# Values split by reading the upper halves of 32-bit floats in place, a key tile moved from VectorE to ScalarE, and a new order of work

### What is the reference?

```python
a_src = jnp.einsum('blhc,hc->bhl', xp, att_src[0])
a_dst = jnp.einsum('blhc,hc->bhl', xp, att_dst[0])
scores = leaky_relu(a_src[:, :, None, :] + a_dst[:, :, :, None], 0.2)
alpha = softmax(scores + mask[:, None, :, :], axis=-1)
out = jnp.einsum('bhij,bjhc->bihc', alpha, xp)          # layer 2
...
x = _layernorm(x + _L0_gnn_ref(x, adj, L0_gnn_a))
x = _layernorm(x + _L1_gnn_ref(x, adj, L1_gnn_a_0, ...))
x = _layernorm(x + _L2_gnn_ref(x, adj, ...))            # 4 heads of 32
x = _layernorm(x + _L3_gnn_ref(x, adj, adj, ...))       # 8 heads of 16, elu
```

### What does the change do?

A bf16 number is the upper half of a 32-bit float. The three parts now are the upper halves of the value, of the first rest and of the second rest, read in place with a step of two 16-bit elements; the casts are gone. The second rest gets a 32-bit room. Layers 2 and 3 each have their own `nkey`, `kbig`, `kneg` and `R`, the sums taken out of PSUM (`TTf`) have a room apart from the first rest, and the outputs lie in it. VectorE makes 2 key tiles per head instead of 3, ScalarE 6 instead of 5. The exponentials of a layer wait for the other layer's matmuls instead of its variance. The order of `together` is new on every engine; layer 2 and the first head of layer 3 are now in the part of the middle graph.

```diff
-OWN = {2: 3, 3: 3}
+OWN = {2: 2, 3: 2}
...
-        nkey = sb("nkey", [128, T, 8])
...
-        UVf = sb("UVf", [128, T * 272])
-        RSf = sb("RSf", [128, T * 272])
-        PCf = sb("PCf", [128, T * 3 * 272], BF16)
+        nkey = {l: sb(f"nkey{l}", [128, T, 8]) for l in (2, 3)}
...
+        PARTS = sb("parts", [128, 3 * T * 272])
+        UVf, RSf, LSf = (PARTS[:, n * T * 272:(n + 1) * T * 272] for n in range(3))
+        uppers = PARTS[:, :].bitcast(BF16).rearrange("p (n x w) -> p n x w", n=3, w=2)
...
-        TTf = RSf
-        O = UVf[:, 0:N].rearrange("p (t c) -> p t c", t=T)
+        TTf = sb("TTf", [128, T * 272])
+        O, OE = (TTf[:, :].rearrange("p (t x) -> p t x", t=T)[:, :, k * D:(k + 1) * D] for k in range(2))
...
-            pc = PCf[:, 0:T * H * NP * 2 * W].rearrange("p (t h n k) -> p t h n k", t=T, h=H, n=NP)
+            pc = uppers[:, :, 0:T * H * 2 * W, 1].rearrange("p n (t h k) -> p n t h k", t=T, h=H)
...
             def exponentials(L, b, general=False):
-                at_least(act, s23[5 - L.layer].var_ready, 2 * b if L.layer == 2 else 2 * b + 2)
+                    at_least(act, s23[5 - L.layer].o_ready, 2 * other_layer.H * at)
+                    at_least(act, s23[5 - L.layer].mv_ready, 3 * at)
...
-            def cast(L, b, n, k):
-                act.activation(pc[:, :, :, n, k * W:(k + 1) * W], whole, ACT.Copy)\
...
             def residue(L, b, k):
-                dve.wait_ge(s.cast1, 2 * b + 2 - k)
                 dve.tensor_tensor(rs[:, :, :, k * W:(k + 1) * W], uv[:, :, :, k, :],
-                                  pc[:, :, :, 0, k * W:(k + 1) * W], ALU.subtract)
+                                  pc[:, 0, :, :, k * W:(k + 1) * W], ALU.subtract)
...
             def last_part(L, b, k):
-                dve.wait_ge(s.cast2, 2 * b + 2 - k)
-                dve.tensor_tensor(pc[:, :, :, 2, k * W:(k + 1) * W], rs[:, :, :, k * W:(k + 1) * W],
-                                  pc[:, :, :, 1, k * W:(k + 1) * W], ALU.subtract)
+                dve.tensor_tensor(ls[:, :, :, k * W:(k + 1) * W], rs[:, :, :, k * W:(k + 1) * W],
+                                  pc[:, 1, :, :, k * W:(k + 1) * W], ALU.subtract)
...
             def mask_products(L, b, k):
-                            mm = pe.matmul(..., mask[:, j, ...], pc[:, j, :, n, W:2 * W], ...)
+                            mm = pe.matmul(..., mask[:, j, ...], pc[:, n, j, :, W:2 * W], ...)
...
             def products(L, b, h, q):
-                            mm = pe.matmul(room, G[:, h % 2, j, 128 * i:128 * i + 128],
-                                           pc[:, j, h, :, :].rearrange("p n k -> p (n k)"), ...)
+                            mm = pe.matmul(room.rearrange("p (n k) -> p n k", n=NP),
+                                           G[:, h % 2, j, 128 * i:128 * i + 128], pc[:, :, j, h, :], ...)
...
-                                mm = pe.matmul(room, G[...], pc[:, j, h, n, :], ...)
+                                mm = pe.matmul(room, G[...], pc[:, n, j, h, :], ...)
```

More of the change, by code:

```diff
@@ L474, in together @@
                 if middle:
+                    load_query(L2, middle[0], 1)
+                if ahead:
+                    load_edges(*ahead, 6)
+                if middle:
+                    load_query(L2, middle[0], 2)
                     load_query(L2, middle[0], 3)
                 if ahead:
-                    load_edges(*ahead, 6)
+                    load_edges(*ahead, 7)
+                if middle:
+                    load_query(L3, middle[0], 0)
+                    restore_blocks(middle[0])
+                    load_query(L3, middle[0], 1)
                 if behind:
                     store(*behind)
-                if ahead:
-                    load_edges(*ahead, 7)
+                if middle:
+                    load_query(L3, middle[0], 2)
+                    load_query(L3, middle[0], 3)
             def in_turn(k):
@@ L593, in combine @@
                 pool.wait_ge(s.combined, 3 * n + 1)
-                pool.tensor_tensor(own, own, R[:, :, h:h + 1].to_broadcast([128, T, W]), ALU.mult).then_inc(s.combined, 1)
+                pool.tensor_tensor(own, own, R[L.layer][:, :, h:h + 1].to_broadcast([128, T, W]), ALU.mult).then_inc(s.combined, 1)
                 pool.wait_ge(s.combined, 3 * n + 2)
@@ L655, in together @@
                     normal_half(behind[0], 0)
+                    root_half(L3, behind[0], 1)
+                    normal_half(behind[0], 1)
                 if ahead:
                     root(0, ahead[0], 0)
-                if behind:
-                    root_half(L3, behind[0], 1)
+                if middle:
+                    combine(L2, middle[0], 0)
+                    combine(L2, middle[0], 1)
+                    combine(L2, middle[0], 2)
                 if ahead:
+                    root(0, ahead[0], 1)
                     normal(0, ahead[0], 0)
-                    root(0, ahead[0], 1)
-                if behind:
-                    normal_half(behind[0], 1)
+                    normal(0, ahead[0], 1)
+                if middle:
+                    root_half(L2, middle[0], 0)
+                    root_half(L2, middle[0], 1)
                 if ahead:
                     root(0, ahead[0], 2)
-                    normal(0, ahead[0], 1)
+                    normal(0, ahead[0], 2)
+                    root(0, ahead[0], 3)
+                    normal(0, ahead[0], 3)
+                    root(0, ahead[0], 4)
+                    normal(0, ahead[0], 4)
+                    root(0, ahead[0], 5)
+                    normal(0, ahead[0], 5)
             def in_turn(k):
@@ L825, in steps @@
                     act.activation(G[:, h % 2, j, :], Q[n % NQ][:, :], ACT.Relu, scale=STEEP,
-                                   bias=kbig[:, j, h:h + 1], saturate=False).then_inc(s.relu_done, 1)
+                                   bias=kbig[L.layer][:, j, h:h + 1], saturate=False).then_inc(s.relu_done, 1)
             def below_zero(b, hf):
@@ L847, in together @@
                 if middle:
[L848 to L860, removed]
+                    xt(1, middle[0], 0)
                     pt_copy(0, middle[0], 7)
                 if behind:
[L863 to L868, removed]
+                    steps(L3, *behind, 1, 0)
+                    steps(L3, *behind, 1, 1)
+                    steps(L3, *behind, 2, 0)
+                    steps(L3, *behind, 2, 1)
                 if middle:
-                    xt(1, middle[0], 0)
                     xt(1, middle[0], 1)
                 if behind:
-                    steps(L3, *behind, 0, 1)
-                    cast(L3, behind[0], 1, 0)
+                    steps(L3, *behind, 3, 0)
                 if middle:
@@ L921, in together @@
                 if middle:
-                    edges(middle[0], 3)
+                    pt_copy(1, middle[0], 2)
+                    edges(middle[0], 2)
+                    expo(1, *middle, 3)
+                    lift(1, *middle, 4)
                 if behind:
@@ L938, in together @@
                     edges(middle[0], 5)
+                    expo(1, *middle, 6)
+                if behind:
+                    steps(L3, *behind, 7, 1)
+                if middle:
                     lift(1, *middle, 7)
-                    expo(1, *middle, 6)
-                    expo(1, *middle, 7)
                     pt_copy(1, middle[0], 6)
                     edges(middle[0], 6)
+                    expo(1, *middle, 7)
+                    pt_copy(1, middle[0], 7)
+                    edges(middle[0], 7)
+                    square(*middle, 7)
                 if ahead:
@@ L994, in together @@
                 if ahead:
-                    lift(0, *ahead, 4)
+                    expo(0, *ahead, 2)
+                    lift(0, *ahead, 3)
                 if middle:
                     steps(L2, *middle, 2, 0)
+                    steps(L2, *middle, 2, 1)
+                    steps(L2, *middle, 3, 0)
                 if ahead:
-                    pt_copy(0, ahead[0], 3)
-                    square(*ahead, 5)
+                    pt_copy(0, ahead[0], 2)
                 if middle:
-                    steps(L2, *middle, 2, 1)
-                if ahead:
-                    expo(0, *ahead, 4)
-                    lift(0, *ahead, 5)
-                if middle:
-                    steps(L2, *middle, 3, 0)
                     steps(L2, *middle, 3, 1)
                 if ahead:
-                    pt_copy(0, ahead[0], 4)
+                    lift(0, *ahead, 4)
+                    expo(0, *ahead, 3)
+                    lift(0, *ahead, 5)
+                    pt_copy(0, ahead[0], 3)
+                    expo(0, *ahead, 4)
+                    expo(0, *ahead, 5)
+                    lift(0, *ahead, 6)
+                if middle:
+                    xtb(L3, middle[0], 0)
+                    xtb(L3, middle[0], 1)
+                if ahead:
+                    pt_copy(0, ahead[0], 4)
+                if middle:
```

(223 more changed lines are left out.)

551 lines of the change are left out of this document (168 added, 383 removed).

### Where does the old version spend its time?

The page is one execution under the profiler, slowest core; times in us unless marked ns, Lnnn a source line. Parts: engine busy times, 40 slices in busy tenths (PEclk is TensorE's granted clock), DMA queues, the critical chain, the costliest instruction groups (busy, mean ns, idle before and its releaser), DMA issues. The chain is left out here.

```text
span 1638.4 us, 46338 instructions
## 1 busy us (share of the span) xinstructions
PE 1410.8 (86%) x18300; PEld 1183.0 (72%) x18300; DVE 1263.6 (77%) x2669; ACT 1125.9 (69%) x1409; POOL 611.7 (37%) x766
## 2 busy tenths in 40 slices
PE   3979989999899888998899988999889998997672
PEld 1646968878687777877688776878768686886572
DVE  1535879988799677995789867998679977896696
ACT  2657759875797737985588746987369774884382
POOL 0312340653336431553406523173333645063205
PEclk9999999999999998998899988999989999998797
DMA  3012124130522105131150304213042212202040
GB/s 107 14 65 84 49 50 122 39 106 3 120 53 99 47 18 129 28 116 30 35 138 17 121 10 102 71 40 104 4 120 53 80 65 56 53 2 91 14 96 15
DMA packets 53793, 105.04 MB, mean 64 GB/s; under 512 B 15554, under 2 KB 32067, under 8 KB 52547
## 3 DMA queue, kind: packets, MB, share of 16 engines
q1 hardware_dynamic: 53570, 101.93, 22.2%
HBM read 37.95 MB, written 4.19 MB: 26 GB/s over the span
## 5 line engine op out<-in xcount | busy, mean ns | idle before, releaser
L825 ACT ACTIVATE arena<-Q,kbig 128x1024 fp8e4<-128x1024 f32 x480 | 514.2, 1139 | 52.7 <-PE op L2026 43.0
L1910 PE MATMUL sp<-xT,aT 128*128 128x512 f32 x512 | 252.5, 616 | 22.1 <-DVE nmax L1164 15.9
L1374 DVE TENSOR_TENSOR arena<-arena,mask 128x768 int32<-128x768 int32 (+1 forms) x288 | 254.5, 903 | 20.7 <-issue 11.2
L745 ACT ACTIVATE arena<-sp 128x1024 f32<-128x1024 f32 x128 | 130.3, 1018 | 196.0 <-PE sp L1915 196.0
L2026 PE MATMUL op<-PCf,arena 128*128 128x66 bf16 x6144 | 215.6, 199 | 36.4 <-issue 19.0
L2026 PEld LDWEIGHTS op<-PCf,arena 128*128 128x128 fp8e4 x6144 | 212.7, 101 | 40.8 <-issue 40.4
L592 POOL TENSOR_TENSOR MVf<-MVf,RSf 128x136 f32<-128x136 f32 (+1 forms) x80 | 56.7, 709 | 476.3 <-DVE MVf L1336 444.6
L2000 PE MATMUL pj<-PCf,mask 128*128 128x136 bf16 (+1 forms) x3072 | 219.2, 236 | 14.6 <-DMA mask<-maskN 7.1
L2000 PEld LDWEIGHTS pj<-PCf,mask 128*128 128x128 fp8e4 x3072 | 213.2, 102 | 21.8 <-issue 18.0
L2021 PE MATMUL op<-PCf,arena 128*128 128x102 bf16 x4096 | 202.6, 208 | 13.7 <-DVE arena L1374 10.8
L1164 DVE CUSTOM_DVE_ANT_0 arena<-sp,arena 128x1024 f32<-128x1024 f32 x128 | 156.4, 1222 | 72.5 <-ACT arena L745 68.7
(11 more groups left out here) (132 smaller groups left out, 2085.6 us busy)
## 6 DMA issues: line engine op xcount, KB each, us to landing
Q<-QR SPq DMA_DIRECT2D x96, 512.0 KB, 5.0
adj_in<-in_adj_dram SPq DMA_DIRECT2D x64, 512.0 KB, 6.0
mask<-maskN SPq DMA_DIRECT2D x8, 1024.0 KB, 5.3
XA<-in_x_dram SPq DMA_DIRECT2D x8, 512.0 KB, 5.0
out_dram<-y_out SPq DMA_DIRECT2D x8, 512.0 KB, 4.6
mask<-maskN SPq DMA_DIRECT2D x8, 128.0 KB, 4.4
att<-in_L_gnn_a_dram SPq DMA_DIRECT2D x16, 0.1 KB, 1.5
a<-in_L_gnn_a_dram SPq DMA_DIRECT2D x8, 0.5 KB
```

The lines of the kernel that those rows point to most:

```text
L745: act.activation(E[i % 2], SP, ACT.Relu, scale=SLOPE - 1.0).then_inc(s.lift_done, 1)
L825: act.activation(G[:, h % 2, j, :], Q[n % NQ][:, :], ACT.Relu, scale=STEEP, bias=kbig[:, j, h:h + 1], saturate=False).then_inc(s.relu_done, 1)
L1374: dve.tensor_tensor(G_bits[:, h % 2, words], G_bits[:, h % 2, words], mask_bits[:, words], ALU.bitwise_and).then_inc(s.g_ready, 1)
L1910: pe.matmul(SP[:, n * HALF:(n + 1) * HALF], aT[:, 128 * i:128 * i + 128], xT[:, n * HALF:(n + 1) * HALF], start=True, stop=False)
```

### How fast was the old version?

| | before |
|---|---|
| time, median of 3 | 1640.38 us |
| time of the profiled execution | 1640.37 us |
| its span in the profile | 1638.4 us |
| TensorE matmul busy | 1410.8 us (86%) |
| TensorE weight load busy (overlaps) | 1183.0 us (72%) |
| VectorE busy | 1263.6 us (77%) |
| ScalarE busy | 1125.9 us (69%) |
| GpSimd busy | 611.7 us (37%) |
| mean granted TensorE clock | 0.946 of full speed |

### Faster or slower?

New time over old: 0.9485, so faster.

The changed kernel takes 1557.09 us (median of 4 runs, 1553.73 to 1557.73) against 1641.0 us: a ratio of 0.9485, 95% interval 0.9468 to 0.9501. It is 84 us faster; 38 us were forecast, and the time lies just under the range.

What follows compares the result with a forecast made beforehand. The prediction took TensorE as the bound, with its 1410.8 us as floor. Ending about 38 us of some 130 us of steady idle time was to bring 1641.0 us to 1602 us, between 1560 and 1680.

Steps and rivals of the forecast that it cites:

- TensorE is the limit, so relief of the others pays only where it ends one of its waits.: Steady stretches: TensorE busy 161.32 and 160.96 of 180 us, VectorE about 143, ScalarE 126 to 130; about 19 us idle.
- The rebuilt order closes a quarter to a third of the steady idle time, about 38 us of some 130.: TensorE's steady stretches: the new order ends about 38 us of idle time, and neither VectorE nor ScalarE becomes the limit.
- The front without crossings between ScalarE and VectorE is the path that shortens.: Front of a layer: four crossings per half become three VectorE instructions in a row; layer 3's need not await layer 2's outputs.
- The key tile moves 74 us off VectorE and 109 us onto ScalarE.: Key tiles: VectorE loses 96 of 775 ns, 74 us; ScalarE gains 96 of 1139 ns, 109 us.
- The casts that ScalarE lost: ScalarE loses 64 casts of about 1.17 us, 75 us; with the added key tiles, net 34 us more.
- TensorE has the same matmuls and columns, so its 1410.8 us are the floor.: TensorE: as many matmuls and columns as before, so its busy time of 1410.8 us is the least possible time.
- The rival that had these reads at the pace of a 32-bit stream: 102- and 66-column products: reads 4 bytes apart cost about 375 us, ending near 1980 us; one in five, milder forms included.

### Why was the forecast right in direction and half too small?

The main cause of the 84 us: TensorE stands still for 83 us less (span less busy time fell from 227.6 to 144.2 us), because the new order no longer parks it behind late results of slower engines, and with this order the front of layers 2 and 3 has no casts. Both parts are needed for it. The changed work took 1678.8 us in the old order, 41 us more than the kernel before, and takes 1557.1 in the new one: the order is worth 122 us there. In the new order the kernel took 1678.7 us with the casts put back on ScalarE in a row, and 1649.8 with the casts and subtractions spread out: without casts it is 93 to 122 us faster. What the order would make of the old work as a whole, with the values packed side by side, was not run; every run with casts in the new order still read the values in place.

- *TensorE is the limit, so relief of the others pays only where it ends one of its waits.* Right. In the old order VectorE lost 67 us of work and TensorE's idle time stayed (227.6 and 223.3 us).
- *The rebuilt order closes a quarter to a third of the steady idle time, about 38 us of some 130.* This is the step that failed, by its size. Between fill and drain the idle time fell from 128.5 to 44.6 us, by 84 us or nearly two thirds. The share was worked out from no row, though the waits could have been priced one by one: two places made up more than half of the steady idle time. Layer 1's transposes waited 48.6 us in all for GpSimd's last normals with ready mask products behind them, and now wait 2.7; moving the second half of these transposes behind a mask product, in the old kernel and with nothing else changed, gave 24 us (1618.3 against 1642.3). Layer 2's products waited 36.4 us, and now 0.0. By the place in the lists, 19.0 us of this was the turn of the loop, at which no engine is named as the one waited for; it now falls ahead of another matmul group, where it costs 11.6 us. Another 14.2 us was waiting for VectorE's cut, which stood in VectorE's list behind an edge tile that waited for its transfer: 24.3 us in all before, 1.2 us after.
- *The front without crossings between ScalarE and VectorE is the path that shortens.* Right, and more hangs on it than the whole forecast of 38 us: with the casts back in the same order and spread out, 93 us are lost: layer 2's mask products wait 33 us more, for the last part, and layer 0's weights wait 23 us more, for exponentials that stand behind casts in ScalarE's list. TensorE is also busy about 30 us longer (1450.0 us, against 1420.3 in the changed kernel with three key tiles on VectorE) at a lower mean clock (0.944 against 0.971).
- *The key tile moves 74 us off VectorE and 109 us onto ScalarE.* The amounts came out about so (between the new kernels with three tiles and with two, the key tiles of VectorE lose 63 us and those of ScalarE gain 99), but little hung on them: with three tiles again the kernel takes 1568.5 us, 11 us more. The casts that ScalarE lost had been busy 73 us in all, where the prediction had 75.
- *TensorE has the same matmuls and columns, so its 1410.8 us are the floor.* Wrong twice, and by luck the two nearly cancel. Reading values 4 bytes apart made the same matmuls slower: with the changed work in the old order the four groups of products in layers 2 and 3 were busy 39 us longer, and the kernel took 41 us more. The rival that had these reads at the pace of a 32-bit stream, put at 375 us and, with milder forms, at one chance in five, is real at a tenth of its size. Against it the clock came back: with the same streams TensorE is busy 1453.7 us in the old order at a mean clock of 0.951, and 1420.3 us in the new one, with three key tiles on VectorE, at 0.971. The ratio of the two clocks alone would make 1424 us of the 1453.7, an estimate. The forecast had no term for the clock, although the steady windows showed it at 0.94.

Still open: the parted rooms, and the exponentials that wait for the other layer's matmuls instead of its variance, were in every run of the new layout and were not tried alone; nor was an order rebuilt around casts, nor the new order with values packed side by side.

### What carries over to other kernels?

On the engine that sets the time, list its waits by place and ask of each what ready work stands behind it in the same list. Here a stop with 7 us of ready matmuls behind it was removed by moving one item, and about half of its 45 us arrived at the end. A change of work can lose in an order that was not made for it and win in one that was (here 41 us slower and 84 us faster), so test the two together as well as apart, and see that a run which puts one back puts back all of it. Look at a stop of TensorE twice, for the wait and for the slower matmuls behind it; but add the second only where its busy time falls as a whole, which it did between the two orders and did not with the one item moved.

### What did the runs show of the hardware?

- The pace of a matmul on values read in place at a step of 4 bytes, busy time by count, the kernel before and the changed work in its order: 102 columns 49.5 to 55.9 ns, 132 columns 64.1 to 71.3 ns, 136 columns 78.6 to 82.0 ns, 66 columns 35.1 to 34.5 ns. The 102 columns are also three pieces of 34 now instead of one of 102, and for them the runs do not tell the piece from the step. The 132 and 136 columns were four pieces of 33 and eight of 17 before the change too: there the step came without a change of pieces.
- GpSimd's normals of one tile (`XB`) took 0.80 us at the median in the new order (2.81 at the longest), and one at 807.58 us took 3.01 us in the kernel before, while VectorE worked without a gap: on tensor-by-tensor operations for the first 2.0 us and on key tiles for the last 1.0. The Trainium skill ("SBUF — State Buffer", section "Who interferes with whom") says that some VectorE instructions lock a pair of ports that GpSimd needs. The overlap in the timeline agrees; no run took it apart. With one item moved in TensorE's list of the kernel before, their mean was still 1782 ns (1781 before), and they cost TensorE 3.7 us instead of 48.6: what counts is who waits for it.
- A turn of the loop over the graphs stops TensorE for up to 3.1 us (after) and 4.0 us (before), four times in each trace, and the trace names no releaser for it.
